# Turning half of the output weights of the first attention on VectorE instead of TensorE

## The chip, the core and the metric

The kernel runs on one NeuronCore of a Trainium2 chip. The metric is the device time of one execution in microseconds (us); less is better. The engines named below are TensorE (PE in the rows, with its weight loads as PEld), VectorE (DVE), ScalarE (ACT), GpSimd (POOL) and SyncE (SP), each with its own queue of instructions that it works off in order; they wait for one another by semaphores. SyncE issues nearly all DMAs here.

## What is computed

A transformer block over 8 sequences of 128 tokens, width 512, all in float32. The part that the change touches is the first attention, with a low-rank projection in front of it and an output projection behind it:

```
z   = (x @ B[ids]^T) @ A[ids]^T                     # rank 16 per sequence
qkv = z @ weight_qkv^T                              # 8 groups of 4 query heads, 1 key and 1 value head
out = softmax(causal(q k^T) / sqrt(128)) v          # attention over the 8 sequences, per token place
x   = x + out @ weight_proj^T                       # weight_proj: 512 x 4096
x   = x + ffn(second_attention(x))                  # second attention with a key cache, then experts
```

## The kernel before, in words

The first attention runs in eight groups of heads (a `for` over `i`; `G` = 8, `HG` = 4 heads a group, `N` = 8 sequences). It is folded: since the inputs have rank 16, the kernel multiplies the weights first. In turn i, TensorE does the weights of group i and at the same time, with the results of group i - 1, the products that end in the residual. Every matrix product that must be exact in float32 is done as three products of a high and a low part (`mm3`: lines 791 to 793). A matrix is split by copying it to the rounded type on ScalarE (`_hi`) and subtracting that from the original (`_lo`).

The steps of one group, by the names that come up below:

- `load_w(g)`, SyncE: the qkv weights of a group, in 128-byte pieces, four DMAs. VectorE transposes them in 32 x 32 blocks (`turn`, line 1635). `load_wp(g)`, SyncE: the output weights of a group (512 x 512, 1 MB) in one DMA, in rows of 2 KB, issued behind the scatters of group g - 2.
- `fold(i, t)`, TensorE: six products with the turned qkv weights. ScalarE copies them out (`folded`, `fvs_hi`); VectorE makes `fvs_lo` (`fold_low`).
- `p_group(i, h)`, TensorE: blocks P0 to P3, the 512 x 128 output weights of one head turned in four transposes of 128 x 128 into the PSUM ring `ps_t` (line 814). ScalarE copies a block to `wpT_hi` (`p_copy`, line 1308), VectorE makes `wpT_lo` (`p_low`, line 1704), and both release the ring's place.
- `z_group(i, j)`: Z0 to Z4, the same for the probabilities of group i - 1 that GpSimd multiplied (`z_products`, line 682), through the same ring; VectorE's part is `z_low` (line 1710).
- `mix_product(i)` and `scores_s(i, s)`, TensorE: the scores; VectorE multiplies and sums them.
- `fold_out(i, h)`, TensorE: value weights times output weights of head h; it needs `fvs_lo` and `wpT_lo`. ScalarE and VectorE split the result into `st`, and SyncE scatters `st` to `fv` in four DMAs a head (`scatter`).
- `z_out(i, s)`, TensorE: the split probabilities of sequence s times `fv`, into one of the two banks `o_bank(s)`. VectorE adds a finished bank to the residual (`x2_sum`, line 1736) and so frees it: `z_out(i, s)` waits for `x2_sum(i, s - 2)`.

The order of each engine is written out by hand, in four lists, one per engine, in the loop over `i`. GpSimd, behind the z products of groups 3 to 6, issues gathers of keys and values for the second attention. The second attention follows, and then the feed-forward part; the change doesn't touch them. In the second attention the same kind of weight is already brought in 128-byte pieces and turned by VectorE (line 1953), split by ScalarE (1456), with low parts on GpSimd (742) and VectorE.

Of the kernel before, what the change touches and what calls it, by code (L numbers as in the profile page):

```python
# [17 lines left out]
F32 = mybir.dt.float32  # L18
# [4 lines left out]
ALU = mybir.AluOpType  # L23
ACT = mybir.ActivationFunctionType
AX = mybir.AxisListType

P = 128
N = 8
HID = 512
NC_ = HID // P  # L30
R = 16
G = 8
HG = 4
# [10 lines left out]
QW = HG * P  # L44
# [11 lines left out]
def block_program(nc, x, ids_adapter, table_pages, cache_len, lora_a, lora_b, w_qkv, w_proj, wq, wk, wv, wo,  # L56
# [4 lines left out]
    with ctx:  # L61
        def at(name, shape, dt, kb):

            return nc.alloc_sbuf_tensor_at(name, shape, dt, offset=base0 + int(kb * KB))

        def sem(name):
            return ctx.enter_context(nc.semaphore(name))
# [3 lines left out]
        wraw = at("wraw", [P, 6, HID], F32, 148)  # L71
        wblk = [at("wblk", [P, NC_, 24, 32], F32, 148), at("wblk_second", [P, NC_, 24, 32], F32, 108)]
        wpraw = [at("wpraw0", [P, HG, HID], F32, 172), at("wpraw1", [P, HG, HID], F32, 12)]
        wpT_hi = at("wpT_hi", [P, HG, HID], F32R, 20)
        wpT_lo = at("wpT_lo", [P, HG, HID], F32R, 160)
        prod = at("prod", [P, 2, HG, P], F32, 28)
# [162 lines left out]
        wp_in = [sem(f"wp_in{i}") for i in range(2)]  # L239
        w_turned = sem("w_turned")  # L240
        w_full = sem("w_full")
        w_done = sem("w_done")
        p_full = sem("p_full")
        p_hi = sem("p_hi")
        p_lo = sem("p_lo")
        fold_full = sem("fold_full")
# [8 lines left out]
        fo_full = sem("fo_full")  # L255
# [124 lines left out]
        def hw_bank(n):  # L380
# [6 lines left out]
        T_FIRST = ["W0", "W1", "W2", "W3", "W4", "W5", "P0", "P1", "P2", "P3"]  # L387
        T_BOTH = ["Z0", "Z1", "P0", "P1", "Z2", "P2", "P3", "Z3", "Z4"]
        T_LAST = ["C0", "C1", "C2", "C3", "C4", "Z0", "C5", "Z1", "Z2", "Z3", "Z4"]
        T_RING = ([(0, m) for m in T_FIRST] + [(i, m) for i in range(1, G) for m in T_BOTH] +  # L390
                  [(G, m) for m in T_LAST])

        def t_pos(i, name):
            return T_RING.index((i, name))

        def t_freed(i, name):

            kind, j = name[0], int(name[1])
            if kind == "W":
                return w_done, j + 1  # L400
            if kind == "P":
                return p_lo, HG * i + j + 1
            if kind == "Z":
                return zt_lo, 5 * (i - 1) + j + 1
            return w0_lo, j + 1

        Z_FIRST = [sum(m // 2 + 1 for m in range(s)) for s in range(N)]
        Z_OF = [s for s in range(N) for _ in range(s // 2 + 1)]
# [52 lines left out]
        def _(sp):  # L461
# [9 lines left out]
                                 blocks[i]).then_inc(wq_in[g % 2], 16)  # L471

            def load_wp(g):
                sp.dma_start(wpraw[g % 2][:], w_proj[:, g * QW:(g + 1) * QW].rearrange("(t p) e -> p t e", p=P)
                             ).then_inc(wp_in[g % 2], 16)

            sp.dma_start(wraw[:], w_qkv[0:6 * P, :].rearrange("(t p) o -> p t o", p=P)).then_inc(wq_in[0], 16)
            sp.wait_ge(id_in, 16)
# [127 lines left out]
        def _(pool):  # L606
# [52 lines left out]
            for which, w in ((0, qn_b), (2, kn_b)):  # L659
                for half in range(2):  # L660
# [6 lines left out]
                pool.tensor_tensor(tabs[:, :, which + 1, 64:128], sin_t[:],  # L667
                                   w[:, 0:64].unsqueeze(1).broadcast_to([P, N, 64]), ALU.mult).then_inc(tab_ok, 1)

            def z_products(g, s):  # L670

                if s == 0:
                    pool.wait_ge(prob, 4 * (g + 1))
                    if g == 0:
                        pool.wait_ge(zl_done, 1)
                    else:
                        pool.wait_ge(zt_full, 5 * g)
                for tp in range(s // 2 + 1):
                    pr = pairs_p[:, s, tp, :, :].unsqueeze(3).broadcast_to([P, HG, 2, R])
                    zz = zl[:, 2 * tp:2 * tp + 2, :].unsqueeze(1).broadcast_to([P, HG, 2, R])  # L680
                    out = z[:, Z_FIRST[s] + tp, :].rearrange("p (h t r) -> p h t r", h=HG, r=R)
                    ins = pool.tensor_tensor(out, pr, zz, ALU.mult)  # L682
                ins.then_inc(z_done, 1)

            for g in range(G):
                for s in range(N):
                    z_products(g, s)
                if g == 3:
                    pool.wait_ge(tab_out, 32 * N)
                if g in (3, 4):  # L690
                    gather(k_rows, kraw, kg_in, idx_a, g - 3, g - 3)
                if g in (5, 6):
                    gather(v_rows, vraw, vg_in, idx_a, g - 5, g - 5)
# [102 lines left out]
        def _(pe):  # L796
# [10 lines left out]
            def ring(i, name, srcs):  # L807

                pos = t_pos(i, name)
                if pos >= 2:  # L810
                    freed, count = t_freed(*T_RING[pos - 2])
                    pe.wait_ge(freed, count)
# [7 lines left out]
                ring(0, f"W{t}", [wraw[:, t, c * P:(c + 1) * P] for c in range(NC_)]).then_inc(w_full, 1)  # L820

            def p_group(g, h):
                if h == 0:
                    pe.wait_ge(wp_in[g % 2], 16 * (g // 2 + 1))
                ring(g, f"P{h}", [wpraw[g % 2][:, ot, h * P:(h + 1) * P] for ot in range(NC_)]).then_inc(p_full, 1)

            def z_group(i, j):
# [44 lines left out]
            def fold_out(g, h):  # L872
                if h == 0:
                    pe.wait_ge(fvs_ok, g + 1)
                if h >= 2:
                    pe.wait_ge(fo_lo, HG * g + h - 1)
                pe.wait_ge(p_lo, HG * g + h + 1)
                mm3(pe, f_bank(h), fvs_hi[:, :], fvs_lo[:, :], wpT_hi[:, h, :], wpT_lo[:, h, :], True, True
                    ).then_inc(fo_full, 1)

# [400 lines left out]
        def _(act):  # L1281
# [16 lines left out]
            def ring(i, name):  # L1298
                return ps_t[t_pos(i, name) % 2]
# [4 lines left out]
                               ACT.Copy).then_inc(w_done, 1)  # L1304

            def p_copy(g, h):
                act.wait_ge(p_full, HG * g + h + 1)
                act.activation(wpT_hi[:, h, :], ring(g, f"P{h}")[:, :], ACT.Copy).then_inc(p_hi, 1)

            def z_copy(i, j):  # L1310
                act.wait_ge(zt_full, 5 * (i - 1) + j + 1)
# [270 lines left out]
        def _(dve):  # L1582
# [72 lines left out]
            def ring(i, name):  # L1655
                return ps_t[t_pos(i, name) % 2]
# [11 lines left out]
            def sums_s(g, s):  # L1668
                dve.wait_ge(y_done, N * g + s + 1)
                if g >= 1 and s == 0:  # L1670
                    dve.wait_ge(smx, 4 * (g - 1) + 2)
                dve.tensor_reduce(score[:, s, :, 0:s + 1],
                                  prod[:, s % 2, :, 0:R * (s + 1)].rearrange("p h (t r) -> p h t r", r=R),
                                  AX.X, ALU.add).then_inc(y_red, 1)
# [14 lines left out]
            def soft_sum(g):  # L1689
# [8 lines left out]
                for tp in range(N // 2):  # L1698
                    dve.tensor_tensor(pairs_p[:, :, tp, :, :], soft[:, :, :, 2 * tp:2 * tp + 2], rr, ALU.mult  # L1699
                                      ).then_inc(prob, 1)  # L1700

            def p_low(g, h):
                dve.wait_ge(p_hi, HG * g + h + 1)
                dve.tensor_tensor(wpT_lo[:, h, :], ring(g, f"P{h}")[:, :], wpT_hi[:, h, :].bitcast(F32), ALU.subtract
                                  ).then_inc(p_lo, 1)

            def z_low(i, j):
                dve.wait_ge(zt_hi, 5 * (i - 1) + j + 1)
                hi = zT_hi[:, 4 * j:4 * j + 4, :].rearrange("p k m -> p (k m)")
                dve.tensor_tensor(zT_lo[:, 4 * j:4 * j + 4, :].rearrange("p k m -> p (k m)"), ring(i, f"Z{j}")[:, :],  # L1710
                                  hi.bitcast(F32), ALU.subtract).then_inc(zt_lo, 1)
# [19 lines left out]
            def x2_sum(i, s):  # L1731
                g = i - 1
                dve.wait_ge(out2_full, N * g + s + 1)
                if g >= 1:
                    dve.wait_ge(out2_done, N * (g - 1) + s + 1)
                dve.tensor_tensor(xin[:, s, :], o_bank(s), xin[:, s, :], ALU.add).then_inc(out2_done, 1)
# [33 lines left out]
            for i in range(1, G):  # L1770
                if i + 1 < G:
                    turn(i + 1)
                if i == 1:
                    masks()
                    dve.wait_ge(tab_ok, 8)
                z_low(i, 0)
                z_low(i, 1)
                fold_low(i)
                p_low(i, 0)
                x2_sum(i, 0)  # L1780
                x2_sum(i, 1)
                p_low(i, 1)
                x2_sum(i, 2)
                products_s(i, 0)
                products_s(i, 1)
                sums_s(i, 0)
                out_low(i, 0)
                z_low(i, 2)
                products_s(i, 2)
                sums_s(i, 1)  # L1790
                x2_sum(i, 3)
                products_s(i, 3)
                p_low(i, 2)
                sums_s(i, 2)
                out_low(i, 1)
                products_s(i, 4)
                sums_s(i, 3)
                x2_sum(i, 4)
                products_s(i, 5)
                p_low(i, 3)  # L1800
                z_low(i, 3)
                sums_s(i, 4)
                out_low(i, 2)
                products_s(i, 6)
                sums_s(i, 5)
                x2_sum(i, 5)
                products_s(i, 7)
                out_low(i, 3)
                z_low(i, 4)
                sums_s(i, 6)  # L1810
                sums_s(i, 7)
                soft_max(i)
                x2_sum(i, 6)
                soft_sum(i)
                x2_sum(i, 7)
# [348 lines left out]
```

## Time and profile before

| | us |
|---|---|
| median of 3 runs | 1518.53 (1517.27 to 1520.14) |
| profiled execution, its own time | 1519.61 |
| its span, first to last instruction | 1517.9 |
| TensorE busy | 1461.4 (96%) |
| VectorE busy | 1212.4 (80%) |
| GpSimd busy | 975.5 (64%) |
| ScalarE busy | 871.7 (57%) |
| first attention, turns i = 1 to 7 | about 61.8 to 276.9 |

The span is the profile's clock; the profiled execution's own time is 1.7 us longer. Busy shares are means over stages. The timeline gives the start of an instruction and its duration; matmuls overlap, so a row can end after the next has started. The chain of waits walks back from the last instruction to what released each step, and says which engine set the time at each point. Times in the rows are from the span's start.

### The profile page before, as it was taken

What the parts mean: (1) busy time and instruction counts of PE and PEld (TensorE: products, weight loads), DVE (VectorE), ACT (ScalarE), POOL (GpSimd) and SP (SyncE); (2) the same over time, 40 slices, a digit from 0 to 9 for tenths busy, and PEclk for the clock granted to TensorE, in tenths of its full rate; (3) what the DMA queues carried; (4) which work ended last, traced back from release to release, by engine and by line L of the source; (5) the groups of instructions that cost most, each with busy time, mean ns of one, the idle gap of its engine ahead of it and who ended that gap; (6) DMA issues with size and microseconds to landing.
All of it is one profiled execution on the core that took longest, in us unless ns stands there. A gap on an engine that the chain in (4) does not pass through costs nothing.

```text
span 1517.9 us, 26757 instructions
## 1 busy us (share of the span) xinstructions
PE 1461.4 (96%) x8536; PEld 1242.3 (82%) x8536; DVE 1212.4 (80%) x2702; ACT 871.7 (57%) x2266; POOL 975.5 (64%) x1297
## 2 busy tenths in 40 slices
PE   6899999989999999999999999999999999999997
PEld 4688888778888888888888888888888888788885
DVE  3888887778888888888888888888888788877765
ACT  2332232356666666666666666666666666666631
POOL 4211442257778787877777778777777877776521
PEclk8999999999999999999999999999999999999999
DMA  8996765233232223223322332232223223221102
GB/s 199 239 199 146 167 137 155 77 75 77 65 78 65 65 69 81 64 72 77 72 63 66 74 74 67 72 84 64 65 67 77 71 66 72 90 60 50 52 15 84
DMA packets 295892, 133.36 MB, mean 88 GB/s; under 512 B 253570, under 2 KB 263170, under 8 KB 295754
## 3 DMA queue, kind: packets, MB, share of 16 engines
q1 hardware_dynamic: 278290, 97.57, 28.2%
q0 software_dynamic: 16464, 33.85, 7.6%
q8 instruction: 70, 1.15, 0.3%
q14 instruction: 68, 0.56, 0.1%
q10 hardware_dynamic: 1000, 0.23, 0.1%
HBM read 107.47 MB, written 7.34 MB: 76 GB/s over the span
## 4 chain that ended last, share of the span: by engine, by line
PE 73%; POOL 11%; issue 7%; DVE 4%; ACT 3%; DMA 1%; ACTq 0%; POOLq 0%; SPq 0%; DVEq 0%
PE ps_t L989 10%; PE ps_o L791 9%; PE ps_o L793 8%; PE ps_o L792 8%; PE ps_b L791 5%; PE ps_b L793 4%; PE ps_b L792 4%; POOL vraw L650 4%; POOL kraw L650 3%; PE ps_q L793 3%; PE ps_q L791 3%; PE ps_q L792 3%; PE ps_a L791 3%; PE ps_a L793 3%; PE ps_a L792 3%
## 5 line engine op out<-in xcount | busy, mean ns | idle before, releaser
L1487 ACT ACTIVATE sm<-sm,mn 128x640 f32<-128x640 f32 x256 | 211.1, 825 | 210.8 <-DVE mn L1977 204.1
L1842 DVE TENSOR_TENSOR pT_lo<-ps_t,pT_hi 128x512 fp32r<-128x512 f32 x320 | 220.3, 688 | 100.8 <-ACT pT_hi L1404 72.4
L650 POOL DMA_INDIRECT kraw<-in_L_cond_k_cache_dram,idx_a x200 | 202.0, 1010 | 90.2 <-issue 72.7
L1404 ACT ACTIVATE pT_hi<-ps_t 128x512 fp32r<-128x512 f32 x320 | 188.7, 590 | 84.4 <-PE ps_t L989 70.7
L650 POOL DMA_INDIRECT vraw<-in_L_cond_v_cache_dram,idx_a x200 | 203.1, 1016 | 48.8 <-issue 43.3
L989 PE MATMUL ps_t<-ident,sm 128*128 128x128 f32 x1280 | 196.1, 276 | 4.1 <-DVE qT_lo L1842 2.3
L989 PEld LDWEIGHTS ps_t<-ident,sm 128*128 128x128 f32 x1280 | 148.4, 140 | 51.6 <-DVE qT_lo L1842 19.3
L682 POOL TENSOR_TENSOR z<-pairs_p,zl 128x128 f32<-128x128 f32 x160 | 59.4, 411 | 172.7 <-DVE pairs_p L1699 172.7
L791 PE MATMUL ps_o<-pT_lo,v_hi 128*128 128x512 f32 x320 | 125.6, 392 | 0.0
L792 PE MATMUL ps_o<-pT_hi,v_lo 128*128 128x512 f32 x320 | 125.2, 391 | 0.0
L793 PE MATMUL ps_o<-pT_hi,v_hi 128*128 128x512 f32 x320 | 125.1, 391 | 0.0
L1977 DVE CUSTOM_DVE_ANT_0 sm<-ps_a,mask,qs 128x640 f32<-128x640 f32 x128 | 112.5, 879 | 11.8 <-PE ps_a L793 7.0
L791 PE MATMUL ps_o<-wo_lo,oT_hi 128*128 128x512 f32 x256 | 117.7, 460 | 4.1 <-ACT kvown L1408 1.5
L1977 DVE CUSTOM_DVE_ANT_0 sm<-ps_b,mask,qs 128x640 f32<-128x640 f32 x128 | 112.8, 881 | 3.6 <-issue 0.4
L791 PE MATMUL ps_q<-wa_lo,x2T_hi 128*128 128x512 f32 x256 | 105.9, 414 | 0.0
L1497 ACT ACTIVATE sm<-sm,rd 128x640 f32<-128x640 f32 x128 | 105.6, 825 | 0.0
L793 PE MATMUL ps_o<-wo_hi,oT_hi 128*128 128x512 f32 x256 | 101.4, 396 | 0.0
L793 PE MATMUL ps_q<-wa_hi,x2T_hi 128*128 128x512 f32 x256 | 101.3, 396 | 0.0
L792 PE MATMUL ps_o<-wo_hi,oT_lo 128*128 128x512 f32 x256 | 100.7, 393 | 0.0
L792 PE MATMUL ps_q<-wa_hi,x2T_lo 128*128 128x512 f32 x256 | 100.4, 392 | 0.0
L791 PE MATMUL ps_a<-kT_lo,qT_hi 128*128 128x320 f32 x256 | 90.2, 352 | 1.7 <-DVEq L1915 1.7
L734 POOL TENSOR_TENSOR v_lo<-vraw,v_hi 128x512 fp32r<-128x512 f32 x64 | 83.1, 1299 | 11.9 <-issue 10.2
(263 smaller groups left out, 4341.3 us busy)
## 6 DMA issues: line engine op xcount, KB each, us to landing
fv<-st SPq DMA_DIRECT2D x128, 128.0 KB, 2.3
tab<-tab_scratch SPq DMA_DIRECT2D x64, 256.0 KB
wblk<-n_L_attn_weight_qkv_dram SPq DMA_DIRECT2D x24, 384.0 KB
wpraw<-_L_attn_weight_proj_dram SPq DMA_DIRECT2D x8, 1024.0 KB, 5.8
mask<-mask_scratch SPq DMA_DIRECT2D x64, 128.0 KB
wtile<-in_L_cond_Wq_dram SPq DMA_DIRECT2D x112, 64.0 KB
wtile<-in_L_cond_Wo_dram SPq DMA_DIRECT2D x112, 64.0 KB
kraw<-in_L_cond_k_cache_dram,idx_a POOLq DMA_INDIRECT x200
```

Source lines behind the costliest of these rows:

```text
L650: pool.indirect_dma_start(raw[:, par, c, :], None, rows_d, bass.IndirectOffsetOnAxis(idx[:, k:k + 1].bitcast(U32), 0)).then_inc(arrived[pa ...
L682: ins = pool.tensor_tensor(out, pr, zz, ALU.mult)
L734: pool.tensor_tensor(v_lo[:, 0:KC, :], vraw[:, par, :, :], v_hi[:, 0:KC, :].bitcast(F32), ALU.subtract).then_inc(vc_lo, 1)
L791: pe.matmul(o, l_hi, r_lo, start=start, stop=False)
L792: pe.matmul(o, l_lo, r_hi, start=False, stop=False)
L793: return pe.matmul(o, l_hi, r_hi, start=False, stop=stop)
L989: mm = pe.transpose(ps_t[bank][:, o * P:(o + 1) * P], i, ident[:])
L1404: act.activation(dst, src, ACT.Copy).then_inc(t_hi, 1)
L1487: act.activation(sm[:, h, :], sm[:, h, :], ACT.Exp, bias=mn[:, h:h + 1], scale=-1.0, accum_out=den[:, h:h + 1]).then_inc(e_done, 1)
L1497: act.activation(sm[:, h, :], sm[:, h, :], ACT.Copy, scale=rd[:, h:h + 1]).then_inc(p_act, 1)
L1842: dve.tensor_tensor(lo, src, hi.bitcast(F32), ALU.subtract).then_inc(t_lo, 1)
L1977: dve.tensor_tensor_reduce(out=sm[:, h, :].rearrange("p (b k) -> p b k", b=2), in0=halves, in1=mask[:, par, :].rearrange("p (b k) -> p b k ...
```

## The change

For groups 4 to 7 (`PB` = 4), blocks P0 to P3 leave TensorE and the PSUM ring. The output weights of such a group come in sixteen DMAs of 64 KB, in pieces of 128 bytes (`wpblk`, in the place of `wpraw`). VectorE turns them by 32 x 32 blocks into `wpT_turn` (`p_turn`), ScalarE copies this to `wpT_hi`, and GpSimd subtracts (its own `p_low`) into `wpT_lo`, which lies on the same bytes as `wpT_turn`. `fold_out` waits for GpSimd's semaphore. Groups 0 to 3 stay as they were.

```diff
+        PB = 4
+        def wp_count(g):
+            return 16 * sum(1 if m < PB else 16 for m in range(g % 2, g + 1, 2))
...
             def load_wp(g):
-                sp.dma_start(wpraw[g % 2][:], w_proj[:, g * QW:(g + 1) * QW].rearrange("(t p) e -> p t e", p=P)
-                             ).then_inc(wp_in[g % 2], 16)
+                if g < PB:
...
+                    return
+                blocks = w_proj[:, g * QW:(g + 1) * QW].rearrange("(k b) (h i a) -> i h b k a", b=32, h=HG, i=4)
+                for h in range(HG):
+                    for i in range(4):
+                        sp.dma_start(wpblk[g % 2][32 * i:32 * i + 32, h, :, :], blocks[i, h]).then_inc(wp_in[g % 2], 16)
...
+            def p_low(g, h):
+                pool.wait_ge(p_hi, HG * g + h + 1)
+                pool.tensor_tensor(wpT_lo[:, h, :], wpT_turn[:, h, :], wpT_hi[:, h, :].bitcast(F32), ALU.subtract
+                                   ).then_inc(p_lo_pool, 1)
...
             for g in range(G):
                 for s in range(N):
                     z_products(g, s)
+                if PB <= g + 1 < G:
+                    for h in range(HG):
+                        p_low(g + 1, h)
...
-                pe.wait_ge(p_lo, HG * g + h + 1)
+                if g < PB:
+                    pe.wait_ge(p_lo, HG * g + h + 1)
+                else:
+                    pe.wait_ge(p_lo_pool, HG * (g - PB) + h + 1)
...
+                    act.wait_ge(p_turned, HG * (g - PB) + h + 1)
+                    act.activation(wpT_hi[:, h, :], wpT_turn[:, h, :], ACT.Copy).then_inc(p_hi, 1)
...
+            def p_turn(g, h):
+                if g < PB:
+                    return
+                if h == 0:
+                    dve.wait_ge(wp_in[g % 2], wp_count(g))
+                dve.wait_ge(fo_full, HG * (g - 1) + h + 1)
+                dve.transpose(wpT_turn[:, h, :], wpblk[g % 2][:, h, :, :].rearrange("p k a -> p (k a)")
+                              ).then_inc(p_turned, 1)
```

VectorE, the head of group 6, before: the qkv weights of group 7 are turned (line 1635), then two z_low, fold_low, p_low(6, 0), x2_sum(6, 0) and (6, 1), p_low(6, 1), x2_sum(6, 2).

```order
261 L1635 STREAM_TRANSPOSE wT_73<-wblk 128x768 x4
262 L1710 TENSOR_TENSOR zT_lo<-ps_t,zT_hi 128x512 x2
263 L1721 TENSOR_TENSOR fvs_lo<-ps_a,fvs_hi 128x128
264 L1704 TENSOR_TENSOR wpT_lo<-ps_t,wpT_hi 128x512
265 L1736 TENSOR_TENSOR xin<-ps_b,xin 128x512 x2
266 L1704 TENSOR_TENSOR wpT_lo<-ps_t,wpT_hi 128x512
267 L1736 TENSOR_TENSOR xin<-ps_b,xin 128x512
```

The same place after (line 1743 is p_turn, 1756 z_low, 1767 fold_low, 1782 x2_sum).

```order
261 L1670 STREAM_TRANSPOSE wT_76<-wblk 128x768 x4
262 L1743 STREAM_TRANSPOSE wpT_turn<-wpblk_54 128x512
263 L1756 TENSOR_TENSOR zT_lo<-ps_t,zT_hi 128x512 x2
264 L1767 TENSOR_TENSOR fvs_lo<-ps_a,fvs_hi 128x128
265 L1743 STREAM_TRANSPOSE wpT_turn<-wpblk_54 128x512
266 L1782 TENSOR_TENSOR xin<-ps_b,xin 128x512 x2
267 L1743 STREAM_TRANSPOSE wpT_turn<-wpblk_54 128x512
268 L1782 TENSOR_TENSOR xin<-ps_b,xin 128x512
```

The transposes of heads 1 and 2 stand where the subtractions of heads 0 and 1 stood, and that of head 0 ahead of both z_low.

TensorE, group 6, before: z_out(6, 1) ends, then mix_product (line 858), P1 (814) and z_out(6, 2).

```order
513 L791 MATMUL ps_b<-fv_64,zT_hi 128x512
514 L792 MATMUL ps_b<-fv_64,zT_lo 128x512
515 L793 MATMUL ps_b<-fv_64,zT_hi 128x512
516 L858 MATMUL ps_o<-folded 128x128 x4
517 L814 MATMUL ps_t<-ident,wpraw_52 128x128 x4
518 L791 MATMUL ps_b<-fv_64,zT_hi 128x512
519 L792 MATMUL ps_b<-fv_64,zT_lo 128x512
520 L793 MATMUL ps_b<-fv_64,zT_hi 128x512
```

The same place after (lines 817 to 819 are the three products, 886 mix_product).

```order
504 L817 MATMUL ps_b<-fv_67,zT_hi 128x512
505 L818 MATMUL ps_b<-fv_67,zT_lo 128x512
506 L819 MATMUL ps_b<-fv_67,zT_hi 128x512
507 L886 MATMUL ps_o<-folded 128x128 x4
508 L817 MATMUL ps_b<-fv_67,zT_hi 128x512
509 L818 MATMUL ps_b<-fv_67,zT_lo 128x512
510 L819 MATMUL ps_b<-fv_67,zT_hi 128x512
```

z_out(6, 2) now stands directly behind mix_product.

GpSimd, behind the z products of group 3 (and in the same way of groups 4 to 6), before: products, then gathers.

```order
33 L650 DMA kraw<-in_L_cond_k_cache_dram,idx_a 128x128 x4
34 L682 TENSOR_TENSOR z<-pairs_p,zl 128x128 x20
35 L650 DMA vraw<-in_L_cond_v_cache_dram,idx_a 128x128 x4
36 L682 TENSOR_TENSOR z<-pairs_p,zl 128x128 x20
37 L650 DMA vraw<-in_L_cond_v_cache_dram,idx_a 128x128 x4
```

The same after (line 690 is the subtraction of the next group's heads).

```order
34 L690 TENSOR_TENSOR wpT_lo<-wpT_turn,wpT_hi 128x512 x4
35 L667 DMA kraw<-in_L_cond_k_cache_dram,idx_a 128x128 x4
36 L705 TENSOR_TENSOR z<-pairs_p,zl 128x128 x20
37 L690 TENSOR_TENSOR wpT_lo<-wpT_turn,wpT_hi 128x512 x4
38 L667 DMA vraw<-in_L_cond_v_cache_dram,idx_a 128x128 x4
```

Four subtractions stand between the products of a group and the gathers.

## Rows read from the trace of the kernel before

**Rows 1.** The page, part 1: busy us (share of the span) and instructions.
```profile
PE 1461.4 (96%) x8536; PEld 1242.3 (82%) x8536; DVE 1212.4 (80%) x2702; ACT 871.7 (57%) x2266; POOL 975.5 (64%) x1297
```

**Rows 2.** Busy time of each engine in a group; then granted clock, DMA, GB/s.
```profile
215.41:246.13 30.72, 30.72 (x182) 26.18 (x182) 25.49 (x51) 9.12 (x17) 11.05 (x24) 1.00 0.44 112
```

**Rows 3.** Chain of waits in group 6: start us, us, what (mix_product, P1, then P3 with Z3).
```profile
223.47 0.89 PE ps_o L858 x8
224.36 0.44 PE ps_t L814 x4
...
234.27 0.87 PE ps_t L814 x8
```

**Rows 4.** Timeline of TensorE, group 6: start us, us, engine, line, operation.
```profile
221.83 0.48 PE L791 MATMUL ps_b<-fv,zT_hi 128*128 128x512 f32 x1
...
224.20 0.60 PE L814 MATMUL ps_t<-ident,wpraw 128*128 128x128 f32 x4
224.55 0.47 PE L791 MATMUL ps_b<-fv,zT_hi 128*128 128x512 f32 x1
...
226.38 0.48 PE L791 MATMUL ps_a<-wpT_lo,fvs_hi 128*128 128x512 f32 x1
...
224.53 0.19 PEld L791 LDWEIGHTS ps_b<-fv,zT_hi 128*128 128x128 f32 x1
```

**Rows 5.** Timeline of VectorE, group 6; in brackets idle time and releaser.
```profile
216.06 3.54 DVE L1635 STREAM_TRANSPOSE wT<-wblk 128x768 f32<-128x768 f32 x4
220.08 0.69 DVE L1710 TENSOR_TENSOR zT_lo<-ps_t,zT_hi 128x512 fp32r<-128x512 f32 x1 [0.48 <-ACT zT_hi L1314]
...
222.58 0.29 DVE L1721 TENSOR_TENSOR fvs_lo<-ps_a,fvs_hi 128x128 fp32r<-128x128 f32 x1 [0.48 <-ACT fvs_hi L1326]
223.07 0.69 DVE L1704 TENSOR_TENSOR wpT_lo<-ps_t,wpT_hi 128x512 fp32r<-128x512 f32 x1 [0.20 <-ACT wpT_hi L1308]
223.68 0.68 DVE L1736 TENSOR_TENSOR xin<-ps_b,xin 128x512 f32<-128x512 f32 x1
```

**Rows 6.** Timeline of ScalarE, group 6.
```profile
222.28 0.27 ACT L1326 ACTIVATE fvs_hi<-ps_a 128x128 fp32r<-128x128 f32 x1
222.43 0.61 ACT L1308 ACTIVATE wpT_hi<-ps_t 128x512 fp32r<-128x512 f32 x1
```

**Rows 7.** Single lines of the second attention: ns min/median/max, first and last start.
```profile
L1953 DVE STREAM_TRANSPOSE wa_turn<-wtile x42: 699/704/705, 318.8 to 1264.5; 128x512 f32<-128x512 f32 x42
...
L742 POOL TENSOR_TENSOR wo_lo<-wo_turn,wo_hi x14: 1259/1292/1302, 443.5 to 1325.7; 128x512 fp32r<-128x512 f32 x14
```

**Rows 8.** A wait of TensorE for x2_sum behind the last group: chain row, then the weight load.
```profile
285.50 0.69 DVE xin L1736
...
286.23 0.42 PEld L900 LDWEIGHTS ps_a<-ident,xin 128*128 128x128 f32 x4 [0.43 <-DVE xin L1736]
```

**Rows 9.** Timeline of GpSimd, group 6.
```profile
215.57 7.24 POOL L682 TENSOR_TENSOR z<-pairs_p,zl 128x128 f32<-128x128 f32 x20 [18.59 <-DVE pairs_p L1699]
```

**Rows 10.** Timeline of SyncE from 182 us; single lines (ns); a scatter's KB and landing (us).
```profile
182.63 0.58 SPq L474 DMA_DIRECT2D wpraw<-_L_attn_weight_proj_dram  x1
188.91 7.58 SPq L470 DMA_DIRECT2D wblk<-n_L_attn_weight_qkv_dram  x4
198.54 14.99 SPq L517 DMA_DIRECT2D fv<-st  x16
...
L509 SPq DMA_DIRECT2D wtile<-in_L_cond_Wo_dram x112: 578/637/1043, 387.7 to 1287.6; - x112
...
L470 SPq DMA_DIRECT2D wblk<-n_L_attn_weight_qkv_dram x24: 588/1965/3639, 39.3 to 194.2; - x24
...
fv<-st SPq DMA_DIRECT2D x128, 128.0 KB, 2.3
```

**Rows 11.** Two cuts of 2 us: load_w's pieces, then load_wp's 2 KB rows.
```profile
131.00:133.00 2.00, 2.00 (x17) 1.88 (x16) 1.80 (x3) 0.76 (x2) 0.00 (x0) 1.00 1.15 181
154.00:156.00 2.00, 2.00 (x20) 2.00 (x19) 2.00 (x4) 0.00 (x0) 1.88 (x6) 1.00 0.96 336
```

More of the change, by code:

```diff
@@ L73, in block_program @@
         wpraw = [at("wpraw0", [P, HG, HID], F32, 172), at("wpraw1", [P, HG, HID], F32, 12)]
+        wpblk = [at("wpblk0", [P, HG, 16, 32], F32, 172), at("wpblk1", [P, HG, 16, 32], F32, 12)]
+        wpT_turn = at("wpT_turn", [P, HG, HID], F32, 160)
         wpT_hi = at("wpT_hi", [P, HG, HID], F32R, 20)
@@ L243, in block_program @@
         p_full = sem("p_full")
+        p_turned = sem("p_turned")
+        p_lo_pool = sem("p_lo_pool")
         p_hi = sem("p_hi")
@@ L389, in block_program @@
         T_LAST = ["C0", "C1", "C2", "C3", "C4", "Z0", "C5", "Z1", "Z2", "Z3", "Z4"]
-        T_RING = ([(0, m) for m in T_FIRST] + [(i, m) for i in range(1, G) for m in T_BOTH] +
+        T_RING = ([(0, m) for m in T_FIRST] + [(i, m) for i in range(1, G) for m in T_BOTH
+                                                         if m[0] != "P" or i < 4] +
                   [(G, m) for m in T_LAST])
@@ L473, in load_wp @@
             def load_wp(g):
-                sp.dma_start(wpraw[g % 2][:], w_proj[:, g * QW:(g + 1) * QW].rearrange("(t p) e -> p t e", p=P)
-                             ).then_inc(wp_in[g % 2], 16)
+                if g < PB:
+                    sp.dma_start(wpraw[g % 2][:], w_proj[:, g * QW:(g + 1) * QW].rearrange("(t p) e -> p t e", p=P)
+                                 ).then_inc(wp_in[g % 2], 16)
+                    return
[3 more added lines that the diff above has]
+                        sp.dma_start(wpblk[g % 2][32 * i:32 * i + 32, h, :, :], blocks[i, h]).then_inc(wp_in[g % 2], 16)
             sp.dma_start(wraw[:], w_qkv[0:6 * P, :].rearrange("(t p) o -> p t o", p=P)).then_inc(wq_in[0], 16)
@@ L822, in p_group @@
             def p_group(g, h):
+                if g >= PB:
+                    return
                 if h == 0:
-                    pe.wait_ge(wp_in[g % 2], 16 * (g // 2 + 1))
+                    pe.wait_ge(wp_in[g % 2], wp_count(g))
                 ring(g, f"P{h}", [wpraw[g % 2][:, ot, h * P:(h + 1) * P] for ot in range(NC_)]).then_inc(p_full, 1)
@@ L1306, in p_copy @@
             def p_copy(g, h):
-                act.wait_ge(p_full, HG * g + h + 1)
-                act.activation(wpT_hi[:, h, :], ring(g, f"P{h}")[:, :], ACT.Copy).then_inc(p_hi, 1)
+                if g < PB:
+                    act.wait_ge(p_full, HG * g + h + 1)
+                    act.activation(wpT_hi[:, h, :], ring(g, f"P{h}")[:, :], ACT.Copy).then_inc(p_hi, 1)
+                else:
+                    act.wait_ge(p_turned, HG * (g - PB) + h + 1)
+                    act.activation(wpT_hi[:, h, :], wpT_turn[:, h, :], ACT.Copy).then_inc(p_hi, 1)
             def z_copy(i, j):
@@ L1700, in soft_sum @@
                                       ).then_inc(prob, 1)
+            def p_turn(g, h):
+                if g < PB:
+                    return
+                if h == 0:
[3 more added lines that the diff above has]
+                              ).then_inc(p_turned, 1)
             def p_low(g, h):
+                if g >= PB:
+                    return
                 dve.wait_ge(p_hi, HG * g + h + 1)
@@ L1775, in _ @@
                     dve.wait_ge(tab_ok, 8)
+                p_turn(i, 0)
                 z_low(i, 0)
@@ L1779, in _ @@
                 p_low(i, 0)
+                p_turn(i, 1)
                 x2_sum(i, 0)
@@ L1782, in _ @@
                 p_low(i, 1)
+                p_turn(i, 2)
                 x2_sum(i, 2)
@@ L1793, in _ @@
                 p_low(i, 2)
+                p_turn(i, 3)
                 sums_s(i, 2)
```

## The prediction

> **What bounds the kernel now.** I read the page first: TensorE is busy for 96% of the span [rows 1]. That is a mean over stages, so I then cut the first attention at the starts of its groups. In the cut of group 6 TensorE is busy for the whole 30.72 us at a granted clock of 1.00, VectorE for 25.5 us, GpSimd for 11 us [rows 2], and the cuts of its neighbours read alike for TensorE. A full row can still hide short waits, so the third view is the chain of waits in one group, number 6 (i counts groups from 0). It holds nothing but TensorE rows, each starting where the one before ends, as 223.47 + 0.89 = 224.36 [rows 3]. So in this stage a microsecond taken out of TensorE's queue is a microsecond off the end, as long as every other engine delivers earlier by as much. Groups 4 and 5 show the same times less 30.72 us a group, apart from one copy of ScalarE; I work in group 6 and multiply.
>
> **What is removed.** Four blocks of four transposes a group (P0 to P3). In the chain one block takes 0.44 us, and P3 with the Z3 behind it 0.87 [rows 3]. 4 x 0.44 = 1.76 us a group, and groups 4 to 7 lose them: 4 x 1.76 = 7.0 us. This is the gain if nothing else becomes late.
>
> **What is late next: the second P block was cover.** After mix_product, TensorE now does P1 and then z_out(6, 2). That product waits for x2_sum(6, 0) of VectorE, which frees its bank. Before, x2_sum(6, 0) starts at 223.68 and takes 0.69, so it ends at 224.37, and the weights of z_out(6, 2) load at 224.53 [rows 4, 5]: only 0.16 us is spare. With P0 and P1 gone TensorE comes there 0.88 us earlier, at 223.65. VectorE doesn't come as much earlier. It starts fold_low at 222.58, for 0.29 us, set by ScalarE's fvs_hi, which follows the folds and not the P blocks [rows 5, 6]. Then stood p_low(6, 0), at 223.07 after 0.20 us of waiting for ScalarE. In its place now stands p_turn(6, 1), which waits for nothing recent (its data came a group ago, its target was read in the group before). I start it at 222.83, about where fold_low ends. VectorE's transpose of the same shape takes 0.70 us [rows 7], and the next row starts 0.08 before the end of one (0.69 from 223.07, then 223.68 [rows 5]). So x2_sum(6, 0) starts at 223.45, ends at 224.14, and TensorE goes on at 224.18, 0.04 after it, as in the stage behind the groups, where an x2_sum of 0.69 from 285.50 is followed by a weight load at 286.23 [rows 8]. That is 0.35 us earlier than 224.53 instead of 0.88: **0.53 us of each group is given back**. Bounds for this term: 0 if VectorE were early enough, and 0.75 if the transpose had to wait for a drained engine, 0.2 later, as p_low did for ScalarE.
>
> **What is covered.** p_turn(6, 0) goes ahead of z_low(6, 0). The four weight transposes end at 219.60 and z_low starts at 220.08, after 0.48 us of waiting for ScalarE [rows 5]. The new 0.70 makes it start at about 220.2 and end at 220.9; its reader z_out(6, 0) is due at 221.83 - 0.44 = 221.39 with P0 gone [rows 4]. Covered with 0.5 us; without that cover each 0.1 us costs 0.4 in all. p_turn(6, 2) stands where p_low(6, 1) waited and ends by about 225.5, while x2_sum(6, 2) can't start before z_out(6, 2) ends, after 225.8. p_turn(6, 3) takes p_low(6, 2)'s place with 0.70 for 0.69, and nothing takes p_low(6, 3)'s, so later in the group VectorE only has less to do.
>
> ScalarE copies the same amount, from SBUF. For the low part GpSimd has no row of this tile; its nearest is the same subtraction in the second attention, 1.26 to 1.30 us [rows 7]. Its z products end at 215.57 + 7.24 = 222.81 [rows 9], ScalarE's first copy at about 223.05 [rows 6]; low part 0 is there at 224.4, and fold_out(6, 0) is due at 226.38 - 0.35 = 226.03 [rows 4]. The later ones have more room. The gathers behind them on GpSimd, in groups 4 to 7, are put off by a few us: they now start behind the z products [rows 9], and the next z products come a group later. That is free.
>
> SyncE issues sixteen DMAs for one. A load of the same 64 KB shape takes 0.637 us (median of 112) to issue, so 10.2 us for 0.58 [rows 10]. Behind it wait the next load_w and the scatters. From 182.63 the pieces go out until 192.8, load_w (7.58 us) until 200.4 instead of 196.5, and the scatter that began at 198.54 starts 1.9 us late. The sixteen scatters take 15 us, of which some 9.3 is issuing (16 x 0.58, the row of load_wp) and the rest waiting for VectorE, so the last four aren't late. The pieces themselves are needed a group later, about 26 us after their last issue. Free.
>
> The pieces are dear by the byte: while load_w's 128-byte pieces ran, the DMA engines moved 181 GB/s at a share of 1.15, while 2 KB rows ran 336 at 0.96 [rows 11]; that is 157 and 350 GB/s a full share, 2.2 times the engine time. A group's 1.05 MB (1024 KB) would then take 6.7 us by this estimate, inside the 26 us, and the sum stays. The Trainium skill, page "DMA: Bandwidth & Descriptors", section Specifications, speaks against this part: it asks for transfers of at least 512 bytes for line rate. The trace agrees with that rule [rows 11]. By the rule alone the sum would end lower than 4.9 or on the other side, with VectorE standing at p_turn for its pieces; by the rows it has 26 - 6.7 = 19 us in hand.
>
> **The sum.** 1.76 - 0.53 = 1.23 us a group, times 4 = **4.9 us** (4.0 to 7.0 by the bounds). The profiled run took 1519.61 us with a span of 1517.9; its span becomes 1513.0. Against the median of the runs, 1518.53, which lies 1.1 below the profiled run: 1513.6. Nothing behind the first attention changes; it starts earlier by this.
>
> **Rivals.**
> - *Full gain*: z_out(6, 2) doesn't wait, because VectorE gets there sooner than I think. For it: nothing but the modelled ends of TensorE's rows. Against: the order of VectorE and 0.16 us of spare. 1518.5 - 7.0 = 1511.5.
> - *GpSimd's low part is the new wait*: fold_out(i, 0) waits for it. It would have to come 1.7 us late, 3.0 instead of 1.29. For it: the engine does z products until 222.81 just before. Against: the narrow spread of its rows. At 2.5 us late 0.8 us more of each group goes, and the gain is 4 x 0.4 = 1.7: 1516.8.
> - *SyncE's queue becomes the bound*, and it ends slower: each piece DMA costs what one of load_w costs, 1.97 us, for 0.637 [rows 10]. From 182.63, sixteen of them (31.5 us), load_w (7.6) and the sixteen scatters (9.3) end at 231.0 and land 2.3 later [rows 10]; z_out(6, 0) reads them and is due at 221.4. That is 12 us a group for the three groups with a load_w: 1518.5 - 4.9 + 36, about 1550. It begins to cost where 16 t = 221.4 - 2.3 - 182.6 - 7.6 - 9.3 = 19.6, at t = 1.2 us an issue. For it: the number of pieces. Against: a load_w DMA has six times the pieces, and of 112 loads of the 64 KB shape none took over 1.04, half of them 0.637 or less. The dear bytes of the pieces [rows 11] make me give it 0.08.
>
> **How the numbers follow.** Forecast 0.67, full gain 0.13, low part late 0.12, SyncE 0.08. The range takes in the full gain with the spread of the runs (1517.27 to 1520.14) and the low-part case: 1510.8 to 1517.2; SyncE's case is left out. 0.2% is 3.0 us, about what a measurement of this kernel can tell from no change. The forecast and the full gain are beyond it, except for a tenth of the forecast; the low-part case lies within: faster 0.73, same 0.20, slower 0.07.
>
> **What would show it.** Groups 4 to 7 at about 29.5 us instead of 30.72; in the chain no P block, and once a group an x2_sum of VectorE ahead of z_out(i, 2), with about 0.5 us of TensorE waiting. No row of TensorE waiting for GpSimd's subtraction, which lasts 1.3 us; sixteen issues of 0.6 us on SyncE. Wrong it would be with groups of 29.0 (no wait), with a wait at fold_out(i, 0), or with VectorE standing at its first p_turn for data.

## The result and the profile after

| | us |
|---|---|
| before, median of 6 runs | 1518.91 (1517.27 to 1520.14) |
| after, median of 6 runs | 1512.70 (1511.60 to 1514.41) |
| ratio | 0.996, 95% interval 0.9947 to 0.9972 |
| profiled execution of after, its span | 1512.9, 1511.2 |

Faster by 6.2 us, with an interval of 4.3 to 8.1; the forecast was 4.9. The page's first part, beside [rows 1]: TensorE has 64 instructions less (16 blocks of four), GpSimd 16 more.

```profile
PE 1456.2 (96%) x8472; PEld 1236.4 (82%) x8472; DVE 1210.9 (80%) x2702; ACT 872.4 (58%) x2266; POOL 996.2 (66%) x1313
```

Group 6 as a cut, from the start of the group to the start of the next, with the columns of [rows 2].

```profile
212.64:242.15 29.51, 29.21 (x165) 24.56 (x164) 25.11 (x51) 9.24 (x17) 16.20 (x28) 1.00 0.58 119
```

29.51 us instead of 30.72, and now the row has a gap: TensorE is busy for 29.21. The chain of waits of group 6, which held nothing but TensorE [rows 3], goes through ScalarE and VectorE at this place (start us, us, what).

```profile
218.14 0.91 PE ps_a L875 x8
...
219.07 0.71 ACT folded L1359
219.78 0.17 ACT fvs_hi L1361
...
219.97 0.04 DVE fvs_lo L1767
...
220.18 0.32 DVE wpT_turn L1743
220.50 0.31 issue
220.81 0.67 DVE xin L1782
...
221.61 0.47 PE ps_b L817
```

It reads: the last fold, ScalarE's two copies, VectorE's fold_low, p_turn(6, 1), x2_sum(6, 0), and only then z_out(6, 2). Before, mix_product and P1 stood in this time. The timeline of TensorE there, matmuls and the weight load, beside [rows 4]:

```profile
220.26 1.05 PE L886 MATMUL ps_o<-folded 128*128 128x128 f32 x8
221.61 0.47 PE L817 MATMUL ps_b<-fv,zT_hi 128*128 128x512 f32 x1 [0.29 <-DVE xin L1782]
...
223.43 0.48 PE L817 MATMUL ps_a<-wpT_lo,fvs_hi 128*128 128x512 f32 x1
...
221.57 0.19 PEld L817 LDWEIGHTS ps_b<-fv,zT_hi 128*128 128x128 f32 x1 [0.46 <-issue]
```

From the start of mix_product to z_out(6, 2) it is 221.61 - 220.26 = 1.35 us, for eight products that take 0.89 in the chain of before [rows 3]. The view of waits (us in total, times, longest) has this once a group, and from group 4 to the end of group 7 no row of TensorE that waits for GpSimd:

```profile
PE ps_b L817 <- DVE xin L1782: 1.2, 4, 0.3
```

The timelines of VectorE, GpSimd and SyncE around group 6, beside [rows 5, 9, 10] (line 1743 is p_turn, 690 GpSimd's low part):

```profile
216.92 0.67 DVE L1743 STREAM_TRANSPOSE wpT_turn<-wpblk 128x512 f32<-128x512 f32 x1
217.51 0.66 DVE L1756 TENSOR_TENSOR zT_lo<-ps_t,zT_hi 128x512 fp32r<-128x512 f32 x1
...
220.54 1.27 POOL L690 TENSOR_TENSOR wpT_lo<-wpT_turn,wpT_hi 128x512 fp32r<-128x512 f32 x1 [0.34 <-ACT wpT_hi L1343]
...
181.22 9.88 SPq L492 DMA_DIRECT2D wpblk<-_L_attn_weight_proj_dram  x16
191.15 7.07 SPq L481 DMA_DIRECT2D wblk<-n_L_attn_weight_qkv_dram  x4
198.26 13.23 SPq L534 DMA_DIRECT2D fv<-st  x16
211.54 8.60 SPq L492 DMA_DIRECT2D wpblk<-_L_attn_weight_proj_dram  x16
```

And a cut of 2 us in which pieces go out, with the columns of [rows 11]:

```profile
214.50:216.50 2.00, 2.00 (x20) 2.00 (x20) 2.00 (x3) 0.00 (x0) 2.00 (x6) 1.00 0.78 122
```

p_turn(6, 0) stands ahead of z_low(6, 0) and delays nobody. GpSimd's low part of head 0 is there at 220.54 + 1.27 = 221.81, and fold_out(6, 0) begins at 223.43. SyncE issues sixteen pieces in 8.6 to 9.9 us.

### The profile page after: what moved, and what is told of

Same layout as the page of the kernel before. It is cut to its first block, busy times and chain, and to the rows that moved or that the text cites. A ratio compares the mean times of both kernels' runs of the same rounds, so it can differ in the third digit from the quotient of the medians.

```text
span 1511.2 us, 26705 instructions
## 1 busy us (share of the span) xinstructions
PE 1456.2 (96%) x8472; PEld 1236.4 (82%) x8472; DVE 1210.9 (80%) x2702; ACT 872.4 (58%) x2266; POOL 996.2 (66%) x1313
## 4 chain that ended last, share of the span: by engine, by line
PE 75%; POOL 10%; issue 6%; DVE 4%; ACT 4%; DMA 1%; ACTq 0%; POOLq 0%; DVEq 0%
PE ps_t L1020 10%; PE ps_o L817 9%; PE ps_o L819 8%; PE ps_o L818 8%; PE ps_b L817 5%; PE ps_b L819 5%; PE ps_b L818 5%; PE ps_q L819 3%; PE ps_q L817 3%; PE ps_q L818 3%; POOL kraw L667 3%; PE ps_a L817 3%; PE ps_a L819 3%; PE ps_a L818 3%; POOL vraw L667 3%
```

## The experiments

The length of a group is read in the same way for all kernels, as the distance between two starts of ScalarE's `fvs_hi`; it is 30.72 in the kernel before for each of the turns 2 to 6. Turn 7 has no next `fvs_hi`; from its `fvs_hi` to TensorE's first transposes of `wraw`, the weights of the second attention, it is 23.69 us before and 22.47 in the changed kernel, so the fourth group gains 1.22 as well. The measured differences are medians, each against the kernel before of the same runs.

| kernel | one group, us | gain in the groups, worked out | measured |
|---|---|---|---|
| changed | 29.50 | 4 x 1.22 = 4.9 | 6.2, and again 3.7 |
| e1, head 1 turned behind the sums | 28.98 | 4 x 1.74 = 7.0 | 7.0 |
| e2, one more transpose | 30.11 | 4 x 0.61 = 2.4 | 2.9 |
| e3, low part on VectorE | 30.43 | 4 x 0.29 = 1.2 | 1.75 |
| e8, GpSimd late | 30.12 | 4 x 0.60 = 2.4 | 1.6 |
| e7, half pieces | 29.52, 37.20, 37.05 | 2 x 1.2 - 6.5 - 6.3 = -10.4 | -11.0 |
| e4, from the third group | 29.10, 34.41, then 28.98 | 1.6 - 3.7 + 4 x 1.74 = 4.9 | 4.3 |
| e5, from the fourth group | 28.98 | 5 x 1.74 = 8.7 | 8.2 |

**The changed kernel again (e6).** No edit.

> The changed kernel beside e5 and the others on one chip, since its 6.2 us under before is 1.3 more than its groups gain. Theory (only the four groups of 29.50 are gained, 4.85 us; the rest is the spread of the runs): between 4 and 6.5 us under before, 1512.4 to 1515, and above e5 by 3.8. Rival (a second gain behind the groups): more than 6.5 under before again, and the second attention's steps shorter in the new profile too.

1514.16 (1513.19 to 1515.02) against 1517.87: 3.7 us, ratio 0.9974 (0.9964 to 0.9985). The groups are 29.50 to 29.52 again. The mean of both differences is 4.95, so the 1.3 us that the first comparison has above its groups are no second gain of the change; the rival falls, and this time the gain is 0.3 under the lower end that I expected. Above e5 of the same runs it lies 4.5 us, where 3.8 were expected. The two first profiles differ by 6.7 us in their spans, partly because that of before holds a single stall that none of the others has (chain of waits of before, second attention: the last of twelve products, which otherwise take 0.12 each):

```profile
572.92 1.16 PE ps_o L793
```

**Head 1 turned behind the sums (e1).**

```diff
                 p_low(i, 0)
-                p_turn(i, 1)
                 x2_sum(i, 0)
                 x2_sum(i, 1)
+                p_turn(i, 1)
```

> The changed kernel, but VectorE turns head 1 behind x2_sum(i, 1) and no longer ahead of x2_sum(i, 0). Theory (the give-back of a group is made by this one transpose on VectorE): TensorE doesn't wait for x2_sum at z_out(i, 2), groups 4 to 7 take 30.72 - 1.76 = 28.96 us instead of 29.50, and the time is about 4 x 0.54 = 2.2 us under the changed kernel's 1512.7: 1510.5. Rival (the full 7.0 us had been gained already, the 0.47 us ahead of z_out(i, 2) is TensorE's own): groups stay at 29.5 and the time at 1512.7. Second rival (low parts of GpSimd are the next wait, since head 1 now comes 1.2 us later): a wait at fold_out(i, 1) takes the place of the other, 29.5 or longer.

1511.87 (1509.71 to 1512.12), ratio 0.995 (0.9937 to 0.9964). A group as a cut:

```profile
188.50:217.48 28.98, 28.98 (x166) 24.49 (x165) 25.12 (x51) 9.35 (x18) 16.20 (x29) 1.00 0.88 170
```

And the timelines of TensorE (mix_product, then z_out(i, 2)) and VectorE (two sums, then heads 1 and 2):

```profile
218.50 1.05 PE L886 MATMUL ps_o<-folded 128*128 128x128 f32 x8
219.31 0.48 PE L817 MATMUL ps_b<-fv,zT_hi 128*128 128x512 f32 x1
...
218.43 1.28 DVE L1782 TENSOR_TENSOR xin<-ps_b,xin 128x512 f32<-128x512 f32 x2
219.62 1.29 DVE L1743 STREAM_TRANSPOSE wpT_turn<-wpblk 128x512 f32<-128x512 f32 x2
```

From mix_product to z_out(i, 2) it is 0.81 us instead of 1.35, TensorE is full again, and nothing else waits: the give-back was this one transpose, 0.54 us a group. One line moved gives back what the change lost. By the differences to before it is 0.8 or 3.3 us better than the changed kernel, by which of its two comparisons one takes; the groups say 2.1.

**One more transpose (e2).**

```diff
...
+                if h == 1:
+                    dve.wait_ge(fo_full, HG * g)
+                    dve.transpose(wpT_turn[:, 3, :], wpblk[g % 2][:, 3, :, :].rearrange("p k a -> p (k a)")
+                                  ).then_inc(p_extra, 1)
                 dve.transpose(wpT_turn[:, h, :], ...
```

> The changed kernel with one more transpose of 128 x 512 on VectorE ahead of p_turn(i, 1) (its result is overwritten later). Theory: VectorE's order ahead of x2_sum(i, 0) sets the wait, so the extra 0.62 us (0.70 less the overlap of 0.08) shows in full: groups 4 to 7 at 30.12 us, TensorE's wait at z_out(i, 2) 0.62 us longer, 4 x 0.62 = 2.5 us over the changed kernel's 1512.7: 1515.2. Rival (TensorE's wait has another cause, and VectorE has room): 1512.7, groups 29.5.

1515.94 (1514.99 to 1518.39), ratio 0.9983 (0.9974 to 0.9992); groups of 30.11. The timelines of VectorE (the added transpose is line 1748) and of TensorE, with its wait:

```profile
221.54 0.70 DVE L1748 STREAM_TRANSPOSE wpT_turn<-wpblk 128x512 f32<-128x512 f32 x1
222.16 0.67 DVE L1750 STREAM_TRANSPOSE wpT_turn<-wpblk 128x512 f32<-128x512 f32 x1
222.76 1.25 DVE L1789 TENSOR_TENSOR xin<-ps_b,xin 128x512 f32<-128x512 f32 x2
...
223.56 0.47 PE L818 MATMUL ps_b<-fv,zT_hi 128*128 128x512 f32 x1 [0.89 <-DVE xin L1789]
```

The added 0.62 us ahead of x2_sum(i, 0) was paid in full: the wait grew from 0.29 to 0.89, as forecast.

**The low part on VectorE (e3).**

```diff
-                if PB <= g + 1 < G:
-                    for h in range(HG):
-                        p_low(g + 1, h)
...
-                if g < PB:
-                    pe.wait_ge(p_lo, HG * g + h + 1)
-                else:
-                    pe.wait_ge(p_lo_pool, HG * (g - PB) + h + 1)
+                pe.wait_ge(p_lo, HG * g + h + 1)
...
             def p_low(g, h):
+                dve.wait_ge(p_hi, HG * g + h + 1)
                 if g >= PB:
+                    dve.tensor_tensor(wpT_lo[:, h, :], wpT_turn[:, h, :], wpT_hi[:, h, :].bitcast(F32), ALU.subtract
+                                      ).then_inc(p_lo, 1)
                     return
...
```

> The changed kernel with the part for GpSimd undone: VectorE subtracts, in the places where its p_low stood before, and the transposes stay on VectorE. Theory: p_low(i, 0) waits for ScalarE's copy (there at 220.46 + 0.05) and, with p_turn(i, 1), delays x2_sum(6, 0) from 220.81 to about 221.75, so groups 4 to 7 take 29.50 + 0.93 = 30.4 us and the time is 3.7 us over the changed kernel's: 1516.4, which leaves 0.3 us of gain a group. Rival (GpSimd's 1.28 us a head are a cost, VectorE's 0.69 would be cheaper): groups 29.5 or less, 1512.7 or less.

1517.13 (1515.91 to 1518.27), ratio 0.999 (0.9981 to 0.9999); groups of 30.43. The timelines of VectorE (line 1743 is here the subtraction, 1737 p_turn) and TensorE:

```profile
222.51 0.69 DVE L1743 TENSOR_TENSOR wpT_lo<-wpT_turn,wpT_hi 128x512 fp32r<-128x512 f32 x1 [0.23 <-ACT wpT_hi L1337]
223.12 0.70 DVE L1737 STREAM_TRANSPOSE wpT_turn<-wpblk 128x512 f32<-128x512 f32 x1
223.75 1.25 DVE L1778 TENSOR_TENSOR xin<-ps_b,xin 128x512 f32<-128x512 f32 x2
...
224.55 0.47 PE L814 MATMUL ps_b<-fv,zT_hi 128*128 128x512 f32 x1 [1.22 <-DVE xin L1778]
```

The subtraction and its wait for ScalarE stand ahead of x2_sum(i, 0) as well. In this order of VectorE, GpSimd's share of the change is worth 0.93 us a group, three quarters of the 1.22. The same subtraction takes 0.69 us here and 1.28 on GpSimd. The Trainium skill, page "GPSIMD Engine Reference", section "Engine selection", gives element-wise work to VectorE because GpSimd is about twice as slow with two inputs. The durations of this case agree with the factor (1.28 / 0.69 = 1.9); the time of the kernel goes the other way, since GpSimd has 1.6 us of room at this place and VectorE none.

**GpSimd made late (e8).**

```diff
+                if h == 0:
+                    pool.wait_ge(fo_full, HG * g)
+                    for e in range(2):
...
+                        pool.tensor_tensor(wpT_lo[:, 3, :], wpT_hi[:, 0, :].bitcast(F32), wpT_hi[:, 0, :].bitcast(F32),
+                                           ALU.subtract).then_inc(p_extra, 1)
                 pool.tensor_tensor(wpT_lo[:, h, :], ...
...
```

> The changed kernel with two more subtractions of 128 x 512 on GpSimd ahead of the low part of head 0 (results overwritten later). Theory (GpSimd's low part is covered by 223.43 - 221.81 = 1.6 us): 2 x 1.28 = 2.56 and some 0.1 for the wait between them make it late by 1.0 to 1.2 us, groups 4 to 7 take 30.5 to 30.7 us and TensorE waits for GpSimd at fold_out(i, 0): 4.0 to 4.8 us over the changed kernel's 1512.7, 1516.7 to 1517.5. Rival (GpSimd has much more room than the rows say, or its rows are rough): no wait, 1512.7. Second rival (less room than read): 2.5 us a group, 1522.

1516.31 (1514.53 to 1517.8), ratio 0.9989 (0.998 to 0.9998); groups of 30.12, which is 0.62 longer, not 1.0 to 1.2. The timelines of GpSimd (line 696 is the added work) and of TensorE at fold_out(i, 0):

```profile
222.18 2.16 POOL L696 TENSOR_TENSOR wpT_lo<-wpT_hi 128x512 fp32r<-128x512 f32 x2 [0.35 <-ACT wpT_hi L1351]
224.30 2.52 POOL L698 TENSOR_TENSOR wpT_lo<-wpT_turn,wpT_hi 128x512 fp32r<-128x512 f32 x2
...
225.72 0.47 PE L825 MATMUL ps_a<-wpT_lo,fvs_hi 128*128 128x512 f32 x1 [0.40 <-POOL wpT_lo L698]
```

The wait is where it was expected, but the two added subtractions, which read one tile twice, took 2.16 us together (1.04 each and the wait between them) instead of 2.56. The real low part started 224.30 - 222.18 = 2.12 us late, and 2.12 - 0.62 = 1.5 us of that was room. The prediction's cover is confirmed; the size that I gave the added work was wrong.

**Half pieces (e7).** Same bytes, same 128-byte pieces, twice the DMAs.

```diff
...
                     for i in range(4):
-                        sp.dma_start(wpblk[g % 2][32 * i:32 * i + 32, h, :, :], blocks[i, h]).then_inc(wp_in[g % 2], 16)
+                        for u in range(0, 16, 8):
+                            sp.dma_start(wpblk[g % 2][32 * i:32 * i + 32, h, u:u + 8, :], blocks[i, h, :, u:u + 8]
+                                         ).then_inc(wp_in[g % 2], 16)
```

> The changed kernel with each of the sixteen DMAs of a group's output weights cut into two of 32 KB; same bytes, same pieces of 128 bytes, twice the issues. Theory (SyncE's issues are free only while they fit; the sum of a group is then 32 x 0.54 to 0.64 + 7.0 for load_w + 16 x 0.63 for the scatters = 34 to 37 us in 29.5): the scatters for z_out(5, 0) and z_out(6, 0) land late by 5 to 6 us each, TensorE stands there for fv, and the time is about 11 us over the changed kernel's: 1524 (1520 to 1527), slower than before. Rival (the queue has room, as its 4 us of waiting in a group's scatters might say; only bytes count): 1512.7, no wait of TensorE for fv.

1528.84 (two runs), ratio 1.0071 (1.0053 to 1.009): slower than before. The timelines of SyncE and of TensorE at z_out(5, 0):

```profile
157.93 16.73 SPq L493 DMA_DIRECT2D wpblk<-_L_attn_weight_proj_dram  x32
174.71 7.28 SPq L481 DMA_DIRECT2D wblk<-n_L_attn_weight_qkv_dram  x4
182.03 12.45 SPq L536 DMA_DIRECT2D fv<-st  x16
194.52 15.92 SPq L493 DMA_DIRECT2D wpblk<-_L_attn_weight_proj_dram  x32
...
196.30 0.79 PE L819 MATMUL ps_b<-fv,zT_hi 128*128 128x512 f32 x1 [6.34 <-DMA fv<-st]
```

And two cuts, during that wait and behind it (granted clock third from the end):

```profile
190.00:196.30 6.30, 0.00 (x1) 0.01 (x1) 2.13 (x5) 1.38 (x3) 2.37 (x5) 0.74 0.86 194
196.30:200.00 3.70, 3.70 (x12) 3.12 (x13) 1.43 (x3) 0.00 (x0) 0.00 (x0) 0.52 0.43 67
```

The queue has no pause any more: 157.93 to 194.52 is 36.6 us from one load to the next, in groups of 29.5, and no row of SyncE waits for a result in that time. z_out(5, 0) waits 6.34 us for its scatters, z_out(6, 0) 5.71, near the 5 to 6 of the theory. But the groups are 7.7 and 7.5 us longer, not 6.3 and 5.7. The clock is the rest: while TensorE stood, the granted clock fell, and behind the wait it is 0.52, that is mostly its lower level of 1.2 GHz, for nearly all of that cut. So most of what lies between the 11 us that were expected and the 14.7 measured is the clock. The 14.7 is against the changed kernel of the same runs (1514.16).

**From the third group on (e4).** As e1, with `PB = 2`.

> As e1, with the output weights in pieces from the third group on (PB = 2, six groups instead of four). Theory: each of groups 2 to 7 loses 1.76 us, 10.6 us in all, against 4.9 in the changed kernel's groups: 5.7 us under its 1512.7, 1507.0. Rival (in the early groups the pieces come late, or VectorE or SyncE have no room there): groups 2 and 3 gain less than 1.76 or get longer, 1510.5 or above.

1514.56 (1512.02 to 1516.84), ratio 0.9974 (0.9964 to 0.9984): no better than the changed kernel. Turn 2 is 29.10 us, turn 3 is 34.41. The chain of waits at the start of turn 3:

```profile
129.18 2.34 DMA fv<-st
131.52 0.04 issue
131.56 0.79 PE ps_b L817
132.35 0.43 PE ps_b L818
...
135.48 0.23 PE ps_b L817
```

And the scatters of turn 2 in the timeline of SyncE:

```profile
116.87 12.89 SPq L534 DMA_DIRECT2D fv<-st  x16
```

Here the queue was the bound, as in the rival of the prediction, but not by that rival's price: the sixteen issues of a load take 8.6 us, not 31.5. Behind the pieces of two loads, the masks and tables that SyncE also issues in the early turns, and load_w, the scatters began at 116.87 instead of 105.65 in the changed kernel, and TensorE stood 3.8 us at z_out(3, 0). The clock costs again: it is 0.50 from 131.5 to 133, and the products there take 0.43 us, later 0.23.

**From the fourth group on (e5).** As e1, with `PB = 3`.

> As e1 (turn of head 1 behind x2_sum(i, 1)), with pieces from the fourth group on (PB = 3, five groups). In e4, with six groups, SyncE had the sixteen issues of one more load ahead of mask, table and weight loads in the early turns, its scatters of turn 2 started at 116.87 instead of 105.65, and TensorE stood 3.8 us at z_out(3, 0) for fv. Theory: without the pieces of group 2 the queue is 6.1 us earlier there, the scatters end at about 120.5, land 2.3 us later and are due at 127.7, so that wait is gone; groups 3 to 7 take 28.98 us, five times 1.74 = 8.7 us under before: 1510.2. Rival (the wait is made by the pieces of group 3 themselves): group 3 longer than 30.72, time not under e1's 1511.9.

1509.65 (1508.31 to 1510.88), ratio 0.9945 (0.9931 to 0.9958): 8.2 us under before, the lowest median, though its interval overlaps that of e1. The timeline of SyncE in the early turns:

```profile
91.02 8.59 SPq L492 DMA_DIRECT2D wpblk<-_L_attn_weight_proj_dram  x16
...
110.39 11.69 SPq L534 DMA_DIRECT2D fv<-st  x16
```

And turn 3 as a cut:

```profile
129.98:158.96 28.98, 28.98 (x166) 24.48 (x165) 25.11 (x50) 9.36 (x18) 12.41 (x25) 1.00 0.90 163
```

The scatters begin 6.5 us earlier than in e4 and end at 122.1; the wait is gone, and TensorE is full.

## Why the prediction was right, and where it was not

- **Sign and size held.** 1513.6 was forecast; 1512.70 and 1514.16 were measured. The sum was 4.9; the groups show 4 x 1.22 = 4.9, which lies in the intervals of both comparisons (4.3 to 8.1 and 2.3 to 5.5 us).
- **The removed blocks** are worth 1.74 us a group (e1), 1.76 in the sum.
- **The give-back** is at the place and by the mechanism that was named, p_turn(i, 1) ahead of x2_sum(i, 0): 0.54 us for 0.53. e1 takes it away, e2 adds 0.61 to it. That it agrees to a hundredth is in part luck: from fold_low to the weights of z_out(6, 2) it is 1.60 us in the working and in the row, with single terms off by up to 0.05 that cancel. TensorE's row shows only 0.29 of it as idle, because the modelled end of mix_product's row covers the rest; the wait of 0.5 that the prediction wanted to see stands in the weight load's row (0.46) and in the distance of 1.35 us. The rival of the full gain falls with this; what the first comparison had above 4.9 did not come again in e6.
- **GpSimd's low part** takes 1.27 to 1.30 us and has 223.43 - 221.81 = 1.62 us of room (the prediction had 226.03 - 224.4 = 1.6); e8 measures 1.5. That rival falls.
- **p_turn(i, 0) is covered**; z_low is not late, since the order of VectorE has room there.
- **SyncE's issues** are 0.54 to 0.62 us each, as means of a load, instead of 0.637 and were free in groups 4 to 7. The step that failed is that rival's break-even, "t = 1.2 us an issue". In e7 the thirty-two issues took 16.7 us, which is 1.05 for one piece of the changed kernel, under that bound, and they cost 12 us of waiting. The working followed one group only, and it put the issuing of sixteen scatters at 9.3 us. Lateness passes from load to load, so what counts is the sum over a group. In e7's queue, which waits for nothing, load_w takes 7.3 us and the scatters 12.5 (median 0.59 for one, but up to 2.1). 16 t + 7.3 + 12.5 must stay under 29.5, which gives t = 0.6, about what a piece takes. So the change has little margin. The first row below is all that SyncE waits in two turns of the changed kernel (150 to 212 us; total, times, longest). In e5 it waits for nothing from 150 to 210 us, and a turn of the queue is 180.85 - 152.24 = 28.6 us in groups of 28.98 (the other rows). In e4's early turns, with masks and tables in the same queue, the sum no longer fits.

```profile
SPq L534 <- DVE st L1774: 3.4, 3, 1.4
...
152.24 8.72 SPq L492 DMA_DIRECT2D wpblk<-_L_attn_weight_proj_dram  x16
...
180.85 8.73 SPq L492 DMA_DIRECT2D wpblk<-_L_attn_weight_proj_dram  x16
```

- **The dear bytes** are no bound: the cut at 214.50 has 122 GB/s at a share of 0.78, that is 156 GB/s a full share, near the 157 from [rows 11], and the DMA engines are not full while the pieces go out. No row of VectorE waits for its pieces. The Trainium skill ("DMA: Bandwidth & Descriptors", Specifications) asks for at least 512 bytes a transfer for line rate. The low rate of this case agrees with it; the gain held all the same, because the transfer had a group's time to hide in.
- **The price of a long wait** was worked out as the wait alone. The runs show another 1.3 to 1.8 us behind a wait of 3.8 to 6.3 (e4: 34.41 - 28.98 - 3.79 = 1.6; e7: 37.20 - 29.52 - 6.34 = 1.3 and 37.05 - 29.52 - 5.71 = 1.8). In the rival of 1550 it was missing.

What stays open: the two comparisons of the changed kernel differ by 2.5 us. Their intervals meet, and single runs of either kernel spread over 2.8 us. Part of that spread goes with the granted clock, whose mean differs from run to run: the fourteen runs of the changed kernel reach from 1511.6 us at 0.993 to 1515.0 at 0.988. In the first profile of the changed kernel it fell behind the last group, in a cut where before and e6 have 1.00 (clock third from the end):

```profile
277.18:281.18 4.00, 3.38 (x12) 3.06 (x13) 2.67 (x5) 1.69 (x3) 2.01 (x6) 0.58 0.00 0
```

How much of the 2.5 is the clock and how much other chance no row shows.

## What to carry to other kernels

When work leaves the engine that bounds a stage, ask which of its instructions was cover, and look at what the other engine does just ahead of the result that is now due: here the order of two instructions on VectorE decided 0.54 of the 1.74 us, and the slower engine was the better place for the subtraction. A queue of issues is free only while the sum of its issues over one turn of the loop stays under the length of that turn; work out that sum, with the issues that take longer than the median, and not the lateness of one turn. Try a change that works in the steady groups also where the queues are busier, as the point at which it stops paying (here between the fourth and the third group) is part of the answer.

## What the runs showed of the hardware

- A stand of TensorE costs more than its length: after 3.8 and 6.3 us without products the granted clock was at the lower level (0.50 and 0.52 in the cuts behind), and 128x512 products took 0.43 us instead of 0.23 until it rose again.
- Issues of the same DMA on SyncE differ: in e7, where SyncE waits for nothing from 120 to 262 us, a scatter takes 0.59 us at the median and up to 3.4.
- SyncE's issue of a DMA of 32 KB takes 16.7 / 32 = 0.52 us, that of 64 KB with the same pieces 0.54 to 0.62: cutting a transfer in two nearly doubles the time in the queue.
- On GpSimd a subtraction of a tile from itself took 1.04 us (e8), one of two tiles 1.28.
- VectorE turned 128 x 512 in 32 x 32 blocks in 0.70 us, while TensorE gained 0.44 us for each block that it no longer turned. The Trainium skill, page "VectorE: DVE Perf Modes", section "Rules for kernel authors", sends 128 x 128 transposes to TensorE if the result may lie in PSUM; where TensorE is the bound and the DMA can place the blocks, this case shows the other choice to be faster by 1.74 us a group (e1).
